# A transformer block on one core: where the block layout of k is made, how the late weights are fetched, and how many buffers v has

### What is the reference?

```python
x = x + attn_block(layernorm(x))     # ternary weights, 8-bit activations, RoPE, 16 heads of 16
x = x + xattn(layernorm(x), ctx)     # attention of tokens to tokens of one sequence, from fixed Wq, Wk
x = x + ffn(layernorm(x))            # Hadamard rotation, ternary gate, up and down weights

# inside attn_block: attention within blocks of 32 tokens
scores = einsum("bnhqd,bnhkd->bnhqk", qb, kb) * scale
attn = softmax(where(causal, -max, scores))
ctx = einsum("bnhqk,bnhkd->bnhqd", attn, vb)
```

### What does the change do?

- `qk_turned` on ACT now copies only q's two chunks (to `qhT`) and then makes all of `kd` from PSUM in four scaled copies, each with a column of `own_head` as the scale. This holds for all eight tiles. `mask_k` on DVE, `spread_k` on SP, and the clearing of one `kd` buffer on POOL are gone.
- Each late weight is fetched in four pieces. The twelve pieces are stages of SP's order; in the plan piece i comes after `spread_v` of tile i // 2.
- `vs` has four buffers where it had two.
- The ranks that order the stages are new nearly throughout, and so are the places of the filler products on PE (16 before, 13 after).

```diff
 R = 2
 VR = 3
+VW = 4
+PIECES = 4
...
-    "v_out": ("act", 0.35, ["project_qkv"], [("v_write", R)]),
+    "v_out": ("act", 0.35, ["project_qkv"], [("v_write", VW)]),
...
-    "qk_turned": ("act", 0.46, ["turn_qk"], [("scores", R), ("spread_k", R)]),
-    "mask_k": ("dve", 1.8, ["qk_turned"], []),
-    "spread_k": ("sp", 2.65, ["qk_turned"], [("scores", R)]),
-    "scores": ("pe", 0.58, ["spread_k"], []),
+    "qk_turned": ("act", 1.5, ["turn_qk"], [("scores", R)]),
+    "scores": ("pe", 0.58, ["qk_turned"], []),
...
-FILLERS = {("turn_q_1", 5): 5, ("ffn_down2", 5): 4, ("turn_q_0", 6): 2, ("turn_q_1", 7): 5}
+FILLERS = {("turn_q_1", 5): 2, ("ffn_down2", 5): 3, ("turn_q_0", 6): 3, ("turn_q_0", 7): 5}
...
+    for i in range(3 * PIECES):
+        nodes["fetch", i] = ("sp", 0.4, [("spread_v", i // 2)], WEIGHT_RANK[3 + i // PIECES])
...
-            load_weight(3, gate_w)
-            load_weight(4, upper_w)
-
-            sp.wait_ge(qkv_integer, HC)
-            load_weight(5, down2_w)
+
+            def fetch(i):
+
+
+                w = 3 + i // PIECES
+                if w == 5:
+                    sp.wait_ge(qkv_integer, HC)
+                src = (gate_w, upper_w, down2_w)[w - 3].rearrange("(c p) m -> p c m", p=P)
...
+                sp.dma_start(dst[:, c:c + n, cols], src[:, c:c + n, cols]).then_inc(weight_loaded[w], 16)
...
-            def spread_k(t):
-
-                if t == 0:
-                    return
-                sp.wait_ge(*ended("qk_turned", t))
-                if t == 1:
-                    sp.wait_ge(cleared[2], 1)
-                if t >= R:
-                    sp.wait_ge(done["scores"], t - R + 1)
-                for h in range(NH // 4):
-                    sp.dma_start(kd[h::NH // 4, t % R, :, h, :],
-                                 qkT[h::NH // 4, t % R, 2:4, :]).then_inc(k_spread[t % R], 16)
-
...
             def qk_turned(t):
-                if t > R:
-
-                    act.wait_ge(k_spread[t % R], k_count(t - R))
-                turned("qk", t, qkT[:, t % R], "scores")
+
+
+                act.wait_ge(done["turn_qk"], t + 1)
+                if t >= R:
+                    act.wait_ge(done["scores"], t - R + 1)
+                src = place("turn_qk", t).rearrange("p (c m) -> p c m", m=P)
+                a.copy(qhT[:, t % R], src[:, 0:2, :])
+                for h in range(NH // 4):
+                    last = a.activation(kd[:, t % R, :, h, :], src[:, 2:4, :], ACT.Copy, scale=own_head[:, h:h + 1])
+                last.then_inc(free_of("turn_qk", t)[0], 1)
...
-            def mask_k(_):
-
-                dve.wait_ge(*ended("qk_turned", 0))
-                for h in range(NH // 4):
-                    v.tensor_scalar(kd[:, 0, :, h, :], qkT[:, 0, 2:4, :], own_head[:, h:h + 1], None,
-                                    ALU.mult).then_inc(done["mask_k"], 1)
```

More of the change, by code:

```diff
@@ L145 @@
                "weigh1": [("loaded", "first")], "turn_z": [("loaded", "first")], "rope": [("loaded", "rope")],
-               "scores": [("loaded", "mask"), ("mask_k", 0)], "spread_v": [("clear", 0)], "rotate": [("loaded", "had")],
+               "scores": [("loaded", "mask")], "spread_v": [("clear", 0)], "rotate": [("loaded", "had")],
                "half_paired": [("weight_out", 4)]}
 WARM_UP = 14
-FILLERS = {("turn_q_1", 5): 5, ("ffn_down2", 5): 4, ("turn_q_0", 6): 2, ("turn_q_1", 7): 5}
+FILLERS = {("turn_q_1", 5): 2, ("ffn_down2", 5): 3, ("turn_q_0", 6): 3, ("turn_q_0", 7): 5}
 BANKS = 8
@@ L175, in group_of @@
     return next(i for i, (first, after_last) in enumerate(GROUPS) if t < after_last)
[L180 to L197, removed]
@@ new lines @@
+TILE_RANK = [0, -36.75, 67.5, 53.25, -51.75, 26.5, 70.75, 15]
+WEIGHT_RANK = [17.5, 289, -1, 389, 21.5, 277]
+CONTEXT_RANK = -1.5
+ENERGY_RANK = [-7.5, 0, -4, -5.5, 2, -11, 0, 2]
+URGENT = {"stats1": 107, "weigh1": 121.5, "centre1": 1, "quant_z": 6.5, "z_turned": 119, "project_qkv": 26,
+          "v_out": -9.5, "rope_add": -0.5, "v_write": 10, "spread_v": -29, "turn_qk": -16.5, "qk_turned": 5,
+          "scores": 3, "shift": -1, "exp": -40.5, "turn_p": 28, "p_turned": 211, "apply_p": 18, "quant_c": 7,
+          "scale_c": -0.5, "turn_c": -6, "c_turned": -2.5, "square": 20.5, "turn_h": 20.5, "ffn_gate": 125.5,
+          "ffn_value": 24, "silu": 2.5, "gated": 28.5, "quant_a": -7.5, "scale_a": 1, "turn_a": 4.5,
+          "a_turned": 11, "rstd3": -12.5, "turn_xln": 9.5, "xln_turned": -9, "mix": 12.5, "add_mix": 1.5,
[4 rows of a table added]
+          "hadamard_0": 7.5, "hadamard_1": 30.5, "half_copied": -1, "half_paired": -3, "largest_q": 18.5,
+          "quant_q_0": 12, "quant_q_1": -1.5, "turn_q_0": 0.5, "turn_q_1": -37.5, "q_turned_1": 45.5,
+          "ffn_down2": 443, "add_out": 1, "store": 0.5, "norm1": 1.5, "rstd1": 5.5, "scale1": -3, "scale_z": 4}
@@ new lines @@
+FOLD_RANK = 1
+SINGLE_RANK = {("stats1", 0): 23, ("stats1", 1): -13.5, ("stats1", 2): 44.5, ("stats1", 4): -57.5,
[4 rows of a table added]
+               ("quant_z", 0): -104, ("quant_z", 1): -1, ("quant_z", 2): -10.5, ("quant_z", 3): 8.5,
+               ("quant_z", 4): -87.5, ("quant_z", 5): -9, ("quant_z", 6): -7.5, ("quant_z", 7): -51,
+               ("turn_z", 0): -164, ("turn_z", 3): 10, ("turn_z", 4): -49.5, ("z_turned", 0): 32,
+               ("z_turned", 1): 39, ("z_turned", 2): 48, ("z_turned", 3): -22.5, ("z_turned", 4): 122,
+               ("z_turned", 5): -29, ("z_turned", 6): -11.5, ("z_turned", 7): -78, ("project_qkv", 0): 19,
+               ("project_qkv", 2): 28.5, ("project_qkv", 3): 68, ("project_qkv", 4): 35.5,
+               ("project_qkv", 5): -10, ("project_qkv", 6): -143, ("project_qkv", 7): -47, ("rope", 1): 12.5,
+               ("rope", 3): 4.5, ("rope", 5): -14.5, ("rope", 6): 31.5, ("rope", 7): 5.5, ("v_out", 0): -100,
+               ("v_out", 1): -17.5, ("v_out", 2): -13, ("v_out", 3): 4, ("v_out", 4): 0.5, ("v_out", 6): -1.5,
+               ("v_out", 7): 192.5, ("rope_add", 0): 63, ("rope_add", 1): -169.5, ("rope_add", 3): -5.5,
+               ("rope_add", 5): 150, ("rope_add", 6): 10, ("rope_add", 7): 10, ("v_write", 0): -21,
+               ("v_write", 1): -1, ("v_write", 2): 54.5, ("v_write", 4): 62.5, ("v_write", 5): 26,
+               ("v_write", 6): -25.5, ("v_write", 7): -31.5, ("spread_v", 0): -91, ("spread_v", 1): -47,
+               ("spread_v", 2): 71.5, ("spread_v", 4): -8.5, ("spread_v", 5): -73, ("spread_v", 6): -192.5,
+               ("spread_v", 7): -13.5, ("turn_qk", 1): -37, ("turn_qk", 3): -0.5, ("turn_qk", 5): 182,
+               ("qk_turned", 0): -35.5, ("qk_turned", 1): -54.5, ("qk_turned", 2): -30, ("qk_turned", 3): 29,
+               ("qk_turned", 4): -43.5, ("qk_turned", 5): -5, ("qk_turned", 6): -50.5, ("qk_turned", 7): 54.5,
+               ("scores", 0): -43.5, ("scores", 1): -2.5, ("scores", 2): -48, ("scores", 3): -26.5,
+               ("scores", 4): 17.5, ("scores", 5): 156, ("scores", 6): 2, ("shift", 0): 53.5,
+               ("shift", 1): 14.5, ("shift", 2): 3, ("shift", 3): -23.5, ("shift", 4): -9.5,
+               ("shift", 5): 19.5, ("exp", 0): 29, ("exp", 1): 40, ("exp", 2): -35.5, ("exp", 3): -11,
+               ("exp", 4): 106.5, ("exp", 5): 8, ("exp", 6): -111, ("exp", 7): -5.5, ("turn_p", 0): -40.5,
+               ("turn_p", 1): 18.5, ("turn_p", 2): 28, ("turn_p", 3): -66.5, ("turn_p", 5): 124,
+               ("turn_p", 6): 218.5, ("turn_p", 7): -33.5, ("p_turned", 0): 6.5, ("p_turned", 1): 24,
+               ("p_turned", 2): 32, ("p_turned", 3): 2.5, ("p_turned", 4): 19.5, ("p_turned", 5): -37,
+               ("p_turned", 6): 3.5, ("p_turned", 7): -77, ("apply_p", 0): -7.5, ("apply_p", 1): -34,
+               ("apply_p", 2): -83, ("apply_p", 3): 1.5, ("apply_p", 4): -21, ("apply_p", 5): -56.5,
+               ("apply_p", 6): -62, ("apply_p", 7): -3, ("context", 0): -52.5, ("context", 1): -18.5,
+               ("context", 2): -34, ("context", 4): 4.5, ("context", 5): 91.5, ("context", 6): 88,
+               ("context", 7): -32, ("quant_c", 0): -143.5, ("quant_c", 1): 67.5, ("quant_c", 2): -77,
+               ("quant_c", 3): 39, ("quant_c", 4): -56, ("quant_c", 5): 10, ("quant_c", 6): 59.5,
+               ("quant_c", 7): 92, ("scale_c", 0): -82, ("scale_c", 1): 220, ("scale_c", 2): 5.5,
+               ("scale_c", 3): -83, ("scale_c", 4): 19, ("scale_c", 5): 19, ("scale_c", 6): -6.5,
+               ("scale_c", 7): -56.5, ("turn_c", 0): 24.5, ("turn_c", 1): -18.5, ("turn_c", 2): 10.5,
+               ("turn_c", 4): -128, ("turn_c", 5): -33.5, ("turn_c", 6): 1, ("turn_c", 7): 69,
+               ("c_turned", 0): 148, ("c_turned", 1): -15, ("c_turned", 4): -82.5, ("c_turned", 5): 19,
+               ("c_turned", 6): -1, ("c_turned", 7): -0.5, ("project_o", 0): -5, ("project_o", 2): -22.5,
+               ("project_o", 3): -15, ("project_o", 4): -4, ("project_o", 5): -9.5, ("project_o", 6): 8.5,
+               ("project_o", 7): -11.5, ("add_o", 0): -8.5, ("add_o", 2): 17.5, ("add_o", 3): 14.5,
```

(143 more changed lines are left out.)

139 lines of the change are left out of this document (4 added, 135 removed), and 110 rows, old and new, of tables (SINGLE_RANK, URGENT).

### Where does the old version spend its time?

How to read it: one execution, slowest core, us unless ns; L and a number is a source line. 1 busy time by engine, 2 the same in 40 slices (tenths; PEclk the granted TensorE clock), 3 DMA queues, 4 the chain that set the end, 5 groups by cost and what they waited for, 6 DMA issues and landing times.

```text
span 164.3 us, 4474 instructions
## 1 busy us (share of the span) xinstructions
PE 149.4 (91%) x1464; PEld 109.5 (67%) x1474; DVE 132.1 (80%) x356; ACT 128.2 (78%) x284; POOL 122.4 (74%) x212
## 2 busy tenths in 40 slices
PE   7686584698999999999999999999999999999993
PEld 7543352576665566667655879465779787889992
DVE  0799999669999695688699649987866899999982
ACT  3329998889999999989987981498978687976460
POOL 8628977978999999845356886976555699798950
PEclk9959999569999999999999999999999999999999
DMA  5999983233124241110000000000000001001014
GB/s 171 392 361 408 399 260 68 55 106 82 42 47 86 53 109 30 52 34 4 2 0 0 4 0 0 2 4 0 0 4 4 0 0 34 2 0 38 0 55 137
DMA packets 13782, 12.51 MB, mean 76 GB/s; under 512 B 5568, under 2 KB 12736, under 8 KB 13632
## 3 DMA queue, kind: packets, MB, share of 16 engines
q1 hardware_dynamic: 13472, 11.45, 22.0%
q10 hardware_dynamic: 288, 0.79, 1.3%
HBM read 9.15 MB, written 2.16 MB: 69 GB/s over the span
## 4 chain that ended last, share of the span: by engine, by line
PE 75%; DMA 9%; DVE 6%; ACT 5%; SPq 2%; issue 1%; DVEq 0%; ACTq 0%
PE banks L1178 33%; PE banks L1163 11%; PE banks L1340 9%; DMA v_scratch<-vs 6%; PE banks L1172 4%; PE banks L1355 4%; DMA context_tables<-in_context 4%; PE banks L1156 2%; PE banks L1320 2%; PE banks L1194 2%; PE banks L1251 2%; PE banks L1269 2%; ACT qkx L961 1%; PE banks L1206 1%; SPq L685 1%
## 5 line engine op out<-in xcount | busy, mean ns | idle before, releaser
L1178 PE MATMUL banks<-up_tables,hT 128*128 128x512 f32 x64 | 30.7, 600 | 0.0
L1340 PE MATMUL banks<-had_tables,uT 128*128 128x128 f32 x128 | 16.7, 276 | 0.0
L1340 PEld LDWEIGHTS banks<-had_tables,uT 128*128 128x128 f32 x128 | 15.7, 192 | 1.3 <-DVE uT L1570 0.8
L1178 PEld LDWEIGHTS banks<-up_tables,hT 128*128 128x128 f32 x64 | 10.9, 190 | 8.3 <-issue 7.9
L848 POOL TENSOR_SCALAR sc<-sc,wscale 128x1 f32<-128x1 f32 x40 | 10.8, 277 | 5.5 <-DVE sc L1438 2.9
L1099 ACT ACTIVATE gu<-banks,sc 128x512 f32<-128x512 f32 x16 | 11.1, 693 | 2.5 <-PE banks L1178 2.4
L982 ACT ACTIVATE qT<-banks 128x512 bf16<-128x512 int16 x15 | 8.7, 595 | 5.1 <-PE banks L1172 4.9
L869 POOL TENSOR_TENSOR gu<-gu,upc 128x512 f32<-128x512 f32 x8 | 10.2, 1275 | 2.4 <-ACT upc L1107 2.4
L886 POOL TENSOR_TENSOR staging<-staging 128x512 f32<-128x512 f32 x7 | 8.9, 1270 | 2.3 <-DVE staging L1570 1.6
L1156 PE MATMUL banks<-ones 128*128 128x128 f32 x60 | 9.6, 323 | 1.0 <-POOL ones L767 1.0
L1156 PEld LDWEIGHTS banks<-ones 128*128 128x128 f32 x60 | 8.9, 234 | 1.0 <-POOL ones L767 1.0
(11 more groups left out here) (179 smaller groups left out, 495.5 us busy)
## 6 DMA issues: line engine op xcount, KB each, us to landing
v_scratch<-vs SPq DMA_DIRECT2D x8, 136.0 KB, 2.4
vd<-v_scratch SPq DMA_DIRECT2D x32, 34.0 KB, 2.0
up_tables<-in_up SPq DMA_DIRECT2D x1, 1025.0 KB, 9.7
uT<-in_gate_w SPq DMA_DIRECT2D x1, 1024.0 KB, 11.3
gu<-in_upper_w SPq DMA_DIRECT2D x1, 1024.0 KB, 13.4
staging<-in_down_w SPq DMA_DIRECT2D x1, 1024.0 KB, 9.6
out<-xs SPq DMA_DIRECT2D x8, 128.0 KB, 1.8
kd<-qkT SPq DMA_DIRECT2D x28, 32.0 KB, 1.8
```

Of the source, the lines that this page charges most:

```text
L1178: last = m(out, left[:, c, :], right[:, c, :], start=(c == 0), stop=(c == chunks - 1))
L1340: last = m(out[:, c * P:(c + 1) * P], uT[:, t % R, chunk, :], had, start=True, stop=True)
```

### How long did it take before?

| | before |
|---|---|
| median time of 3 runs | 165.84 us (165.79 to 166.02) |
| time of the profiled execution | 166.11 us |
| its span in the profile | 164.3 us |
| PE busy | 149.4 us (91%) |
| DVE busy | 132.1 us (80%) |
| ACT busy | 128.2 us (78%) |
| POOL busy | 122.4 us (74%) |
| DMA, mean over the span | 12.51 MB, 76 GB/s |
| largest shares of the chain that ended last | PE 75%, DMA 9%, DVE 6%, ACT 5% |

### Did it help?

Run time went up by 2.7%.

| | before | after |
|---|---|---|
| median time (4 runs each, side by side) | 165.93 us (165.79 to 166.64) | 170.67 us (169.59 to 171.20) |
| ratio, 95% interval | | 1.0268 (1.0209 to 1.0328) |
| span of the profiled execution | 164.3 us | 168.6 us |
| PE busy | 149.4 us | 149.2 us |
| ACT busy | 128.2 us | 135.5 us |

The account below looks back on a forecast made before the run. PE was taken to bound the kernel from about 40 us on. A gain of 3 to 6 us in the front, less 1 to 4 us for PE's waits on ACT, gave net 2 us off: 163.7 us, range 161.0 to 166.8.

Parts of the forecast that it names:

- PE is busy from 40 us on, and the gain must come from the front: Whole kernel: PE does nothing but work from about 40 us, so what can be won lies before that.
- The price of the copies: ACT, each tile: five copies of 256 columns for one of 512 add 1.26 us, 8 to 10 us for eight tiles.
- The first scores would start 2 to 4 us earlier: Front: late weights behind v writes, four v buffers, and scores without k's masking or later transfers bring 2 to 4 us.
- the 3 to 6 us that the sum had for the front: Front: first scores 2 to 4 us earlier plus 1 to 2 us from less low clock, 3 to 6 us together.
- Another 1 to 2 us from less time at the low clock: Front, where PE's granted clock is 0.72 in 30:40: less time at the low clock brings 1 to 2 us more.
- The front's gain would reach the end: Front to end: the 3 to 6 us count toward the kernel's time, less only 1 to 4 us for PE waits.
- the term of 1 to 4 us for PE's waits on ACT from 25 to 80 us: Attention, 25 to 80 us: 1 to 4 us taken back, as some ACT work slides past 80 us.
- strongest way to the other side: Attention: ACT sets the pace, PE waits 6 us and more, kernel 167.5 us; slower by over 0.2% had chance 0.18.

### Why was the prediction wrong?

The prediction was 163.7 us (161.0 to 166.8), faster with a chance of 0.73. The kernel took 170.67 us, 2.7% more than before. The main cause is ACT's time for the scaled copies of k: with three of the four left out, the changed kernel's ratio to the old one falls from 1.0268 to 1.0069, and the old kernel with nothing but three spare ACT copies for each tile, which nobody waits for, takes 174.20 us, as long as the old kernel with the new way of making k (174.07 us).

- PE is busy from 40 us on, and the gain must come from the front. That PE sets the end while it is full was right (it was busy for 9.47 of 10 us in 40:50, and the chain that ended last lay on it from 48.2 us on). The profile showed beside it that ACT was busy for 56.8 of the 60 us from 20 to 80 us, so two engines were full at once; the prediction saw this and still priced one of them as if it had room.
- The price of the copies: 1.26 us more for each tile. The start times show 1.23 us. That it came out so close is partly luck: the sum took the recorded duration of a plain copy (0.371 us), which contains overlap, for copies with a scale, which are dearer, and the two errors cancel (plain copies follow each other after 0.27 us, scaled ones after 0.36).
- The first scores would start 2 to 4 us earlier, by weights fetched behind the v writes, a free v buffer, and k without masking. They did by 4.9 us, at 25.2 in place of 30.1 us, but mostly for another reason. DVE's masking had been done by 24.2 us in the old kernel, and with the new way of making k alone the first scores start at 31.8 us. In the changed kernel with the weights fetched whole and early again they still start at 26.4. What is left is the new order, in which ACT no longer takes the sums over two late weights (1.90 and 1.95 us) ahead of the first scores; no run changed the order alone, so this is by elimination. Of this lead PE turned 2.5 us into work (from 20 to 30 us it was busy for 8.00 in place of 5.49 us), less than the 3 to 6 us that the sum had for the front.
- Another 1 to 2 us from less time at the low clock. This didn't come. Over 20 to 50 us the granted clock was 0.94, 0.72 and 1.00 before, 0.81, 1.00 and 0.83 after: the mean is the same within 0.01. The low stretch came back when PE stood idle for 2.19 us before 44.2 us; the 32 score products behind it took 1.10 us, and the same 32 at 47.7 us took 0.64.
- The front's gain would reach the end. It didn't. The last tile's scores start at 75.5 us, and at 75.9 before: 7.2 us from one tile's scores to the next (50.3 us for seven steps) in place of 6.5 us (45.8 us) ate the lead of 4.9 us. Even with three of the four scaled copies of each tile left out, so that the first scores start at 25.1 and the last at 72.2 us, the kernel takes 167.31 us, no less than before. Nor does taking away the wait for a v buffer show as a gain: with four buffers alone the old kernel takes 165.86 us, ratio 0.9977 (0.9927 to 1.0026).
- The step that failed is the term of 1 to 4 us for PE's waits on ACT from 25 to 80 us. From 30 to 80 us PE was idle for 7.9 us in place of 1.2, so the term was 6.7 us. Set against the 2.5 us of the front it gives 4.2 us, and the span grew by 4.3. Not all of the 6.7 us is due to the added copies: with three of four left out PE was still idle for 5.2 us there, 4.0 more than before, and the two longest waits from 30 to 50 us (1.1 and 1.5 us) then ended with DVE. So the rest of the change, most likely its order, brought waits that the sum had at nothing, and the three copies added 2.7 us to them. The reasoning behind the term was that some of ACT's work would slide past 80 us while PE found other tiles' products. But ACT takes its stages in a fixed order, each tile passes through it in over twenty of them, and PE's own fixed order came again and again to a product that waited for ACT or for what stood behind it. In the old order 8.6 us more of ACT time (24 copies of 0.36 us) cost 7.7 us. The "strongest way to the other side", ACT setting the pace of the attention part, is what happened; its 167.5 us was too low because a front's gain of 4.5 us was still counted in it, where 2.5 came.
- What the new order does: in it the same three copies cost about 3.3 us (1.0268 less 1.0069), in the old order 7.7 us. For the rest of the change (order, fetches, buffers, k without transfers) 0.7% (0.3% to 1.1%) stays as a loss when the copies are left out. With the late weights issued whole and early again the changed kernel took 171.62 us (ratio 1.0352), so the pieces aren't to blame for that. The new order moved ACT's sums over the late weights from 22, 25 and 30 us to 53, 55 and 70 us, but these explain a part at most: with three of the four copies left out, 2.8 of the 4.0 us of added idle time on PE fall between 30 and 50 us (idle for 3.97 us in place of 1.15), and the first of these sums begins at 50.7 us there. No run changed the order or moved the sums alone, so the source of the 0.7% stays open.

The Trainium skill, page "ScalarE: Activation LUTs", section "What ACT_TABLE_LOAD costs", gives an ACTIVATE 186 ns and 0.833 ns per column with immediate operands, about 93 ns more for each operand that is a column of its own per partition, and an overlap of about 93 ns between neighbours. By that, a scaled copy of 256 columns would follow the last after 399 ns, and a plain one after 306 ns, an estimate from that page. For copies out of PSUM the trace of the changed kernel shows 360 and 270 ns: the 90 ns for the scale column agree, and both are nearly 40 ns shorter. The spare scaled copies, which read SBUF, followed each other after 403 ns (1.21 us for three), which agrees.

### What carries over to other kernels?

When the bounding engine is full and a second one is busy for 95% of the same stretch, price work that is added to the second at nearly its full length: in the old order 8.6 us of it cost 7.7 us, and 9.7 us of spare copies cost 8.3. An order with other waits in it hides more: in the changed kernel the same 8.6 us cost 3.3. Balance is read from the stretch and not from the whole span, over which ACT was busy for only 78%. To learn what an engine's time is worth before a rewrite, add copies to a spare buffer that nobody waits for, of about the length of the new work; here they gave a ratio of 1.0499 where the real change of k, in the same order, gave 1.0493.

### What did the runs show of the hardware?

- An ACT copy of 256 columns out of PSUM whose scale is a column per partition took a third longer than a plain one: the next instruction began 0.48 us after a copy of 512 columns, 0.27 us after one of 256 without a scale, and 0.36 us after one of 256 with it (0.40 us where it read SBUF). Their recorded durations (0.58, 0.37 and about 0.52 us) overlap and would overstate the sum.
- The transfers that spread k over the partitions (28 of 32 KB, 1.8 us each to land) cost the old kernel nothing that shows: without them and without DVE's masking of the first tile, with one scaled copy of k per tile in their place (ACT busy for 128.9 in place of 128.2 us), it took 1.0027 (1.0003 to 1.0051) of its time.
